# Cross attention with gated low-rank projections on one Trainium2 core: q parts stored once and loaded by row, ctx in 2 KB rows, and a reordered prologue

### Which function is being tuned?

```python
def L0_xattn(q, k, v, Wq, Wk, Wv):              # k = v = ctx
    qp, kp, vp = relu(q @ Wq.T), relu(k @ Wk.T), relu(v @ Wv.T)
    # heads: 16 of 8 features
    A = softmax(8 ** -0.5 * einsum('bqhd,bkhd->bhqk', qh, kh))
    return einsum('bhqk,bkhd->bqhd', A, vh)

def svd_moe(x, Wm, U, S, V, b, idx, gates):
    xvs = einsum('bsd,bkrd->bksr', x, V[idx]) * S[idx][:, :, None, :]
    eo = einsum('bksr,bkor->bkso', xvs, U[idx])
    return x @ Wm.T + einsum('bkso,bk->bso', eo, gates) + b

def L0_ffn(h, ...):
    logits = relu(h.mean(axis=1) @ gw1.T + gb1) @ gw2.T + gb2
    top_vals, idx = top_k(logits, 2)
    gates = softmax(top_vals)
    q, k, v = (svd_moe(h, *P, idx, gates) for P in (Pq, Pk, Pv))   # q also times 8 ** -0.5
    return svd_moe(attention(q, k, v), *Po, idx, gates)

x = x + L0_xattn(layernorm(x), ctx_1024, ctx_1024, Wq, Wk, Wv)
x = x + L0_ffn(layernorm(x), ...)
```

### What was edited?

q is stored in DRAM once per part, as [half of the chunk, part, feature of a head, head, token], in one transfer, and loaded by six transfers of 16 rows, each row 8 KB with all heads; the repeated slots are made by reading a part again. k keeps its six slots in DRAM in an order with slots outermost. To have heads innermost in the rows, the output features of the q and k weights are permuted as they are copied out of PSUM. ctx is loaded with four successive tokens in a row of 2 KB, and the copy of its transpose puts the tokens in order. In the prologue the small vectors are loaded later and all by the sync engine, the copies of the layer 1 weights come in the third chunk, the clearing of the third stack comes in the second, and the shift rows of chunk 0 are sent by the sync engine ahead of the third chunk's loads.

```diff
     ALU, ACT, AX = mybir.AluOpType, mybir.ActivationFunctionType, mybir.AxisListType
     x_d = x.rearrange("(p b) t f -> (b t) p f", b=2)
-    c_d = ctx_in.rearrange("(p b) t f -> (b t) p f", b=2)
+    c_d = ctx_in.rearrange("(c n) t f -> c (n t) f", c=NC)
     o_d = out.rearrange("(p b) t f -> (b t) p f", b=2)
-    qpd = [nc.dram_tensor(f"q_parts_dram{k}", [H, DH, SLOTS, TOK], bf16, kind="Internal").ap() for k in range(2)]
-    kpd = [nc.dram_tensor(f"k_parts_dram{k}", [H, DH, SLOTS, TOK], bf16, kind="Internal").ap() for k in range(2)]
+    qpd = [nc.dram_tensor(f"q_parts_dram{k}", [2, PARTS, DH, H, TOK // 2], bf16, kind="Internal").ap() for k in range(2)]
+    kpd = [nc.dram_tensor(f"k_parts_dram{k}", [SLOTS, DH, H, TOK], bf16, kind="Internal").ap() for k in range(2)]
     zd = nc.dram_tensor("z_dram", [NC, D, TOK], f32, kind="Internal").ap()
...
     NAMES = ["wq", "wk", "wv", "qW", "kW", "vW", "oW", "qV", "kV", "vV", "oV", "qU", "kU", "vU", "oU"]
     NW = len(NAMES)
     TURNED = ((3, 11), (4, 5, 6, 7), (8, 9, 10), (12, 13, 14))
-    COPIES = ((0, 3, 1), (0, 11, 1), (1, 4, 4), (2, 8, 3), (3, 12, 3))
+    COPIES = ((0, 3, 1), (0, 11, 1), (1, 4, 1), (1, 5, 3), (2, 8, 3), (3, 12, 1), (3, 13, 2))
+    BY_HEAD = ("wq", "wk", "qW", "kW", "qU", "kU")
     W_DONE = 3 + len(COPIES) + 1
     SCALED = ("wq", "qW", "qU")
     WI = {n: i for i, n in enumerate(NAMES)}
...
         z = sb("z", [128, NP, D])
         fT = sb("fT", [128, TOK])
         cT = [sb(f"cT{k}", [128, TOK]) for k in range(RING)]
-        qpart = [sb(f"qpart{k}", [128, PARTS, TOK], bf16) for k in range(2)]
+        qpart = [sb(f"qpart{k}", [128, 2, PARTS, TOK // 2], bf16) for k in range(2)]
         kpart = [sb(f"kpart{k}", [128, PARTS, TOK], bf16) for k in range(2)]
         q_rest = sb("q_rest", [128, TOK])
         k_rest = sb("k_rest", [128, TOK])
...
         mT_ps = s1[0][:, 0:128].bitcast(bf16).rearrange("p (b c) -> p b c", b=2)
-        d_w3, d_w, d_vec = sem("d_w3"), sem("d_w"), sem("d_vec")
+        d_w3, d_w, d_vec, d_gate = sem("d_w3"), sem("d_w"), sem("d_vec"), sem("d_gate")
         d_x, d_ctx = sem2("d_x"), sem2("d_ctx")
         d_qput, d_kput = sem2("d_qput"), sem2("d_kput")
         d_qget = [sem(f"d_qget{k}") for k in range(RING)]
...
                     sp.dma_start(w_nat[:, n, :].rearrange("o (e r) -> o e r", e=E),
                                  u_src[name].rearrange("e o r -> o e r")).then_inc(arrived, 16)
-            def vectors():
-
-                sp.dma_start(qb_c[:], qb[:, None]).then_inc(d_vec, 16)
-                sp.dma_start(kb_c[:], kb[:, None]).then_inc(d_vec, 16)
+            def gate_vectors():
+
+                sp.dma_start(gw1_nat[:], gw1).then_inc(d_gate, 16)
+                sp.dma_start(gb1_c[:], gb1[:, None]).then_inc(d_vec, 16)
+                sp.dma_start(gw2T[0:GH, :], gw2.rearrange("e g -> g e"), allow_slow_non_contiguous=True).then_inc(d_vec, 16)
+                sp.dma_start(gw2T[GH:GH + 1, :], gb2[None, :]).then_inc(d_vec, 16)
+
+            def bias_vectors():
+
+                sp.dma_start(vb_bc[:], vb[None, :].broadcast_to([128, D])).then_inc(d_vec, 16)
+                sp.dma_start(ob_bc[:], ob[None, :].broadcast_to([128, D])).then_inc(d_vec, 16)
+                sp.dma_start(qb_c[:], qb.rearrange("(h d o) -> d h o", d=DH, o=1), allow_slow_non_contiguous=True).then_inc(d_vec, 16)
+                sp.dma_start(kb_c[:], kb.rearrange("(h d o) -> d h o", d=DH, o=1), allow_slow_non_contiguous=True).then_inc(d_vec, 16)
+
+            def rank_vectors():
+
                 for j, s_ in enumerate((qS, kS, vS, oS)):
                     sp.dma_start(s_col[:, j:j + 1], s_.rearrange("e r -> (e r)")[:, None]).then_inc(d_vec, 16)
...
             def load_ctx(c):
                 if after(c.n - 1):
                     sp.wait_ge(cT_ps, c.n - 1)
-                sp.dma_start(ctx_sb[c.k][:], c_d[:, c.c * NP:c.c * NP + NP, :]).then_inc(d_ctx[c.k], 16)
+                sp.dma_start(ctx_sb[c.k][:], c_d[c.c].rearrange("(r j) f -> r j f", j=NP)).then_inc(d_ctx[c.k], 16)
             def load_cT(c):
...
                 sp.wait_ge(q_lo, c.n + 1)
                 if after(c.n - 1):
                     old = Chunk(c.n - 2)
-                    sp.wait_ge(d_qget[old.r], old.w * 16 + 16)
-                slots = qpd[c.k].rearrange("h d s t -> (h d) s t")
-                sp.dma_start(slots[:, 0:4, :].rearrange("f (r s) t -> f r (s t)", r=2),
-                             qpart[c.k][:, 0:2, :].rearrange("f s (r t) -> f r (s t)", r=1).broadcast_to([128, 2, 2 * TOK])
-                             ).then_inc(d_qput[c.k], 16)
-                sp.dma_start(slots[:, 4:6, :], qpart[c.k][:, 0:3:2, :]).then_inc(d_qput[c.k], 16)
+                    sp.wait_ge(d_qget[old.r], old.w * 96 + 96)
+                sp.dma_start(qpd[c.k].rearrange("b s d h t -> (d h) (b s) t"),
+                             qpart[c.k][:].rearrange("f b s t -> f (b s) t")).then_inc(d_qput[c.k], 16)
             def put_k(c):
                 sp.wait_ge(k_lo, c.n + 1)
                 if after(c.n - 1):
                     old = Chunk(c.n - 2)
                     sp.wait_ge(d_kget[old.r], old.w * 32 + 32)
-                slots = kpd[c.k].rearrange("h d s t -> (h d) s t")
-                sp.dma_start(slots[:, 0:6:2, :], kpart[c.k][:]).then_inc(d_kput[c.k], 16)
-                sp.dma_start(slots[:, 1:5:2, :], kpart[c.k][:, 1:3, :]).then_inc(d_kput[c.k], 16)
-                sp.dma_start(slots[:, 5, :], kpart[c.k][:, 2, :]).then_inc(d_kput[c.k], 16)
+                slots = kpd[c.k].rearrange("s d h t -> (d h) s t")
+                sp.dma_start(slots[:, 1:6:2, :], kpart[c.k][:]).then_inc(d_kput[c.k], 16)
+                sp.dma_start(slots[:, 0:4:2, :], kpart[c.k][:, 1:3, :]).then_inc(d_kput[c.k], 16)
+                sp.dma_start(slots[:, 4, :], kpart[c.k][:, 2, :]).then_inc(d_kput[c.k], 16)
             def put(c):
...
                     sp.wait_ge(s2_ps, (c.n - 2) * 8)
                 def get_q():
-                    sp.wait_ge(d_qput[c.k], c.u * 32 + 32)
-                    sp.dma_start(qst[c.r][0:ROWS].rearrange("r h p t -> r h (p t)"),
-                                 qpd[c.k].rearrange("h d s (b t) -> (d s b) h t", b=2)).then_inc(d_qget[c.r], 16)
+                    sp.wait_ge(d_qput[c.k], c.u * 16 + 16)
+                    for b in range(2):
+                        for pair, part in enumerate((0, 0, 1)):
+                            row = ROWS // 2 * b + 2 * DH * pair
+                            sp.dma_start(qst[c.r][row:row + 2 * DH].rearrange("r h p t -> r (h p t)"),
+                                         qpd[c.k][b, part:part + 2].rearrange("s d h t -> (s d) (h t)")).then_inc(d_qget[c.r], 16)
                 def get_k():
                     sp.wait_ge(d_kput[c.k], c.u * 48 + 48)
                     for b in range(2):
-                        sp.dma_start(kbd[c.r][b:ROWS:2, :, S * b:S * b + S, :].rearrange("r h t p -> r h (t p)"),
-                                     kpd[c.k].rearrange("h d s (b t) -> b (d s) h t", b=2)[b]).then_inc(d_kget[c.r], 16)
+                        sp.dma_start(kbd[c.r][ROWS // 2 * b:ROWS // 2 * b + ROWS // 2, :, S * b:S * b + S, :].rearrange("r h t p -> r h (t p)"),
+                                     kpd[c.k].rearrange("s d h (b t) -> b (s d) h t", b=2)[b]).then_inc(d_kget[c.r], 16)
                 if c.layer == 0:
                     get_k()
...
                 weight(n, d_w)
             load_ctx(Chunk(2))
             load_x(Chunk(3))
-            vectors()
-            for j in range(3):
-                put(Chunk(j))
-                sp.wait_ge(c_kbd, j + 1)
-                get(Chunk(j))
-                if j == 1:
-                    load_ctx(Chunk(3))
-                    load_x(Chunk(4))
+            put(Chunk(0))
+            sp.wait_ge(c_kbd, 1)
+            get(Chunk(0))
+            gate_vectors()
+            put(Chunk(1))
+            bias_vectors()
+            sp.wait_ge(c_kbd, 2)
+            get(Chunk(1))
+            load_ctx(Chunk(3))
+            put(Chunk(2))
+            shift_in(Chunk(0))
+            sp.wait_ge(c_kbd, 3)
+            get(Chunk(2))
+            load_x(Chunk(4))
+            rank_vectors()
             load_x(Chunk(5))
             for s in STEPS:
                 if of(s.ahead, 0):
...
             def low_part(c, which):
                 rs, mid, rest, part, order, lo, put, stores = {
-                    "q": (q_r, q_mid, q_rest, qpart, (1, 2), q_lo, d_qput, 32),
+                    "q": (q_r, q_mid, q_rest, qpart, (0, 2), q_lo, d_qput, 16),
                     "k": (k_r, k_mid, k_rest, kpart, (1, 0), k_lo, d_kput, 48)}[which]
                 pool.wait_ge(rs, c.n + 1)
                 if after(c.u * stores):
                     pool.wait_ge(put[c.k], c.u * stores)
-                nc.gpsimd.tensor_copy(part[c.k][:, order[0], :], rest[:]).then_inc(mid, 1)
+                if which == "q":
```

(89 more changed lines are left out.)

### What did one profiled run look like?

How to read it: one execution, slowest core, us unless ns; L and a number is a source line. 1 busy time by engine, 2 the same in 40 slices (tenths; PEclk the granted TensorE clock), 3 DMA queues, 4 the chain that set the end, 5 groups by cost and what they waited for, 6 DMA issues and landing times.

```text
span 675.3 us, 23585 instructions
## 1 busy us (share of the span) xinstructions
PE 607.4 (90%) x9754; PEld 440.4 (65%) x9754; DVE 471.1 (70%) x1254; ACT 328.2 (49%) x655; POOL 216.1 (32%) x324
## 2 busy tenths in 40 slices
PE   3634979899898989899999999999999999999995
PEld 1423767677676767666666776667667766776784
DVE  3473768788787868776787686767676767675752
ACT  3611658787787867464444233323342234323360
POOL 4570345445354534333332022202220222112010
PEclk9965979999898989899999999999999999999997
DMA  7997598999989897877768684577567846785311
GB/s 160 246 275 150 142 233 217 263 242 251 265 220 260 222 260 181 227 205 206 196 165 211 174 205 144 145 175 184 160 151 174 206 138 153 173 206 145 70 37 32
DMA packets 193764, 126.06 MB, mean 187 GB/s; under 512 B 24014, under 2 KB 181358, under 8 KB 193646
## 3 DMA queue, kind: packets, MB, share of 16 engines
q1 hardware_dynamic: 192568, 124.17, 72.1%
q10 hardware_dynamic: 1090, 0.39, 0.5%
HBM read 64.05 MB, written 58.72 MB: 182 GB/s over the span
## 4 chain that ended last, share of the span: by engine, by line
PE 65%; DMA 13%; SPq 5%; DVE 4%; issue 4%; ACT 4%; POOL 2%; ACTq 1%; DVEq 1%; POOLq 0%
PE ps_s L1078 15%; PE ps_av L1112 8%; DMA qst<-q_parts_dram 7%; PE ps_s L1098 6%; PE ps_a L1017 5%; PE ps_a L1018 4%; DMA q_parts_dram<-qpart 4%; PE ps_a L1046 3%; SPq L343 3%; PE ps_a L1061 3%; PE ps_a L1013 3%; PE ps_a L1040 2%; PE ps_a L1007 2%; PE ps_a L1047 2%; PE ps_a L1025 2%
## 5 line engine op out<-in xcount | busy, mean ns | idle before, releaser
L625 ACT ACTIVATE prob<-ps_s 128x512 f32<-128x512 f32 x256 | 144.2, 598 | 116.3 <-PE ps_s L1098 115.0
L772 DVE TENSOR_REDUCE mx<-ps_s 128x8 f32<-128x512 f32 x256 | 164.7, 686 | 37.9 <-PE ps_s L1078 35.9
L1078 PE MATMUL ps_s<-kbd,qst 96*64 96x128 bf16 x2048 | 142.2, 293 | 30.7 <-DMA qst<-q_parts_dram 15.1
L1078 PEld LDWEIGHTS ps_s<-kbd,qst 96*64 96x64 bf16 x2048 | 104.9, 125 | 72.2 <-issue 35.4
L1098 PEld LDWEIGHTS ps_s<-qst,kbd 102*128 102x128 bf16 x2048 | 85.9, 118 | 41.2 <-issue 36.8
L1098 PE MATMUL ps_s<-qst,kbd 102*128 102x64 bf16 x2048 | 91.7, 199 | 8.6 <-DMA qst<-mxT 8.1
L438 POOL CAST qpart<-q_rest 128x512 bf16<-128x512 f32 x32 | 19.5, 610 | 226.0 <-DVE q_rest L750 226.0
L1112 PEld LDWEIGHTS ps_av<-prob,vbd 128*18 128x18 f32 x4096 | 60.3, 98 | 34.8 <-issue 19.9
L1112 PE MATMUL ps_av<-prob,vbd 128*18 128x64 f32 x4096 | 82.0, 221 | 0.1
L802 DVE TENSOR_TENSOR att<-ps_av,rden 64x128 f32<-64x128 f32 x256 | 73.8, 288 | 4.8
L632 ACT COPY av_sb<-ps_av 128x512 f32<-128x512 f32 x64 | 37.6, 587 | 63.2 <-PE ps_av L1112 62.8
(11 more groups left out here) (126 smaller groups left out, 930.0 us busy)
## 6 DMA issues: line engine op xcount, KB each, us to landing
kbd<-k_parts_dram SPq DMA_DIRECT2D x64, 384.0 KB, 6.2
qst<-q_parts_dram SPq DMA_DIRECT2D x32, 768.0 KB, 7.2
q_parts_dram<-qpart SPq DMA_DIRECT2D x32, 512.0 KB, 3.2
k_parts_dram<-kpart SPq DMA_DIRECT2D x32, 384.0 KB, 3.4
k_parts_dram<-kpart SPq DMA_DIRECT2D x32, 256.0 KB, 3.5
q_parts_dram<-qpart SPq DMA_DIRECT2D x32, 256.0 KB, 4.2
x<-in_x_dram SPq DMA_DIRECT2D x16, 256.0 KB, 6.7
ctx_sb<-in_ctx_dram SPq DMA_DIRECT2D x16, 256.0 KB, 6.9
```

What stands on the lines that cost most here:

```text
L625: nc.scalar.activation(prob[n % 4].rearrange("p h t -> p (h t)"), s2[n % 2][:], ACT.Exp).then_inc(exp_ok, 1)
L772: nc.vector.tensor_reduce(mx[:, 2 * g:2 * g + 2, :].rearrange("q b (g p) -> q g b p", p=NP)[:, :, :, p], s1[unit % 2][:].rearrange("q (g b ...
L1078: last = nc.tensor.matmul(s1[unit % 2][S * a:S * a + S, 128 * j:128 * j + 128], qst[c.r][0:ROWS, h, p, :], kbd[c.r][0:ROWS, h, :, p], star ...
```

### What were the times without the change?

| | |
|---|---|
| median of 3 runs | 675.21 us (674.26 to 681.67) |
| profiled execution | 677.03 us, span 675.3 us |
| mean granted clock | 0.953 |
| PE busy | 607.4 us (90%) |
| DVE busy | 471.1 us (70%) |
| ACT busy | 328.2 us (49%) |
| POOL busy | 216.1 us (32%) |
| DMA moved | 126.06 MB in 193764 packets, mean 187 GB/s |

### What was expected?

The prediction took the kernel as bound by transfers in the prologue and partly in layer 0, then by TensorE. Gains of 12 + 6 + 2 + 4 = 24 us gave 675 - 24 = 651 us, 8 times in 10 between 639 and 665 us.

### Did it help?

Slower: a run takes 2.0% more time than it did.

The changed kernel takes 688.67 us (687.47 to 689.03, 4 runs) against 674.74 us before, a ratio of 1.0202 (95% interval 1.016 to 1.0244). It is slower by 2.0%, where 651 us, a gain, was forecast.

A forecast was written before the change was run, and what follows sets the result against it.

The forecast's parts named there:

- Bound by transfers in the prologue and partly in layer 0, by TensorE in layer 1: Whole kernel: transfers limit the prologue and partly layer 0, TensorE the rest; layer 1, with TensorE full, gives nothing.
- Fewer bytes and fewer pieces, so 12 us less of waiting for q: TensorE's waits for q's load: 2.7 in place of 3.1 MB a chunk saves 12 of 15.1 us.
- The first shift rows land sooner, and weight copies make way for chunk 1: Prologue: a lighter queue brings the first shift rows 6 us sooner; moving weight copies behind chunk 1 gives 2 us.
- With fewer gaps layer 0's granted clock rises, worth 4 us: Layer 0: fewer gaps lift the granted clock of 0.95 somewhat, an estimated 4 us over the layer.
- The forecast's strongest case for a slower kernel: Layer 0 q loads 1 us later each step, first shift 5 us later: near 696 us; slower by over 1%, 0.03.
- 8 KB rows in place of 512-byte pieces: q's load: the same 768 KB a chunk comes in 8 KB rows, so fewer pieces; no separate gain was given.

### Why was the prediction wrong?

**The main cause is where the loads land in SBUF.** In both kernels q and k of a chunk (8 sequences) come back from DRAM into 96 partitions. The change put the rows of the chunk's first half on partitions 0 to 47 and those of the second on 48 to 95, and loaded q 16 adjacent partitions at a time. With nothing but the alternate order of before put back, the changed kernel went from 688.67 to 664.09 us, with the same packets and bytes, and the sync queue's share of the 16 DMA engines from 77.8% to 62.2%. The other way round, adjacent halves alone (with q's load in two) took the old kernel from 675.72 to 688.47 us. One 8 KB row took 778 ns in the mean on adjacent partitions and 482 ns on every second one.

**The second cause is one load out of place.** In the reordered prologue x of chunk 4 was issued at 61.58 us in place of 40.42, behind the store, shift rows and loads of chunk 2. Work of step 0 stands behind it in the program of the vector and scalar engines, so the vector engine sat 13.81 us and TensorE 8.94 us. With this load alone moved back the changed kernel took 678.28 us, 10.4 us less, of which its profiled execution shows 4.5. The two overlap: both repairs give 659.56 us, a ratio of 0.9773 to the kernel before.

Point by point:

- *Bound by transfers in the prologue and partly in layer 0, by TensorE in layer 1.* Right. Steps 17 to 28, all of layer 1, take the same time in the kernel before, in the changed one and in every experiment (22.2 us each from step 20 on); the differences between these kernels arise before step 17, in step 29 and in the tail.
- *Fewer bytes and fewer pieces, so 12 us less of waiting for q.* This step failed. The counts were right (111.79 MB against 124.17, 21% fewer packets), and the conclusion that the load would be lighter was not: the waits rose from 15.1 to 27.6 us, 10.0 of them in the prologue, where there had been none, and 17.6 in layer 0. The forecast priced a transfer by its bytes and its number of pieces and did not ask on which partitions they land. The sum was 24 us in the kernel's favour; with the rows on alternate partitions and the load of x moved back, 16.6 us came (676.12 to 659.56). In steps 1 to 15 of layer 0 the waits for q were then 6.8 us in place of 15.1, so 8.3 us of the 12.
- *The first shift rows land sooner, and weight copies make way for chunk 1.* Right in direction, too large for this kernel: the prologue ended 4.2 us sooner, at 59.2 us, where 6 us from the shift rows and 2 us from the weight copies were forecast. With both repairs it ended 7.7 us sooner. TensorE's wait for the shift rows fell from 8.1 to 3.8 us, but their four issues took 10.40 us, and a wait of 7.4 us for chunk 1's q load came ahead of it.
- *With fewer gaps layer 0's granted clock rises, worth 4 us.* It fell from 0.95 to 0.93 in the stretch from 200 to 300 us, and over steps 1 to 15 TensorE was busy 241.3 us in place of 239.0, while the waits grew. With both repairs the waits shrank, the granted clock over these steps was 0.99 in place of 0.96, and TensorE was busy 235.9 us: a gain of 3.1 us, near the forecast term once its premise held.
- *The forecast's strongest case for a slower kernel* was one more us in each step of layer 0, because q comes in six loads in place of one, and first shift rows 5 us late. The direction held in layer 0, at half a us a step (7.2 us in 15 steps), but not the reason: with six loads on alternate partitions the kernel is faster than before. The first shift rows did not make step 0 late; it began 4.2 us sooner. That the reordered prologue would move the load of x was in the diff and was not priced.
- *8 KB rows in place of 512-byte pieces.* They do pay on the same partitions: in 512-byte pieces the changed kernel took 709.4 us, in one run, in place of 688.67. On alternate partitions this was not tried.

The Trainium skill's page "SBUF — State Buffer", section "Door 1: The DMA port swizzle", says that the rate of a DMA depends on how many of 16 SBUF ports its partitions reach, that 16 adjacent partitions from 0 reach 4 and 32 reach 8, and gives 104 and 189 GB/s for them at 1 MiB. The direction agrees. An estimate from the mean rows here, for 16 engines that all move such rows at once: 16 x 8192 bytes gives 168 GB/s in 778 ns on 16 adjacent partitions and 272 GB/s in 482 ns on 16 partitions out of 32. The measurement decides: a factor of 1.6 and higher rates than the page's, perhaps since consecutive loads, which lie on different partitions, overlap here, which was not tested. Mere adjacency is not all of it: two loads of k of the same form, both on 48 adjacent rows, took 69 ns for a 512-byte packet on rows 0 to 47 and 50 ns on rows 48 to 95 of the changed kernel. No run was made to vary the ports alone, so that ports are the reason is the page's explanation and is not proved here.

It also stays open how the 24.6 us of the placement divide between q's loads and k's, since the rows of both must agree. In the DMA engines' time the gain was about even: 57 us of 16 engines in q's 8 KB rows and 59 us in the 512-byte packets, k's loads among them.

### What carries over to other kernels?

Before a change to a transfer is priced by bytes or row length, write down which partitions each single DMA touches: here blocks of 16 partitions for q and 48 for k lost more than halving the store and 8 KB rows gained, and a stride of two won it back with no other edit. Look for the loss in the granted clock and TensorE's busy time as well as in its waits. Read DMA share and GB/s of one stretch together, since a share that rises while the rate falls shows dearer bytes. When a prologue is reordered, list the issue time of every load against its first reader, as one late load can stop engines whose next work does not need it but stands behind work that does.

### What did the runs show of the hardware?

- The cost of a packet depended on where it and its neighbours in the queue land: 8 KB took 778 ns in the mean on 16 adjacent partitions at a time and 482 ns on every second of 32, while the fastest hundredth took 309 and 307 ns or less, so the same row can go as fast in either place. The mean 512-byte packet took 33 to 52 ns over these kernels.
- Equal loads on different rows cost differently: 48 adjacent rows of 512-byte pieces took 69 ns a packet on rows 0 to 47 and 50 ns on rows 48 to 95 in layer 1 of the changed kernel (60 and 47 ns in the old kernel with adjacent halves).
- Placement changed more than the loads it moved: with alternate partitions for q and k the median load of x, which that edit leaves as it was, landed 4.3 us after its issue instead of 8.0.
- Issues can take long in the prologue: four shift-row transfers that take about 3.1 us to issue in later steps took 10.40 us at 45.91 us of the changed kernel, and six q loads 7.75 us at 34.98 us, in place of 2.7 to 3. TensorE waited for chunk 1's q load until 51.21 us, so earlier transfers were still under way; that they held up the issues is inferred.
- The granted clock of layer 0 was 0.99 over steps 1 to 15 where the waits for q summed to 7 or 8 us, and 0.96, 0.95 and 0.93 where they summed to 15.1, 17.6 and 16.9 us, so it went with these waits in the main and was not fixed by their sum.
